# A prologue of two groups ahead of a selective scan, and the last two groups' queries and keys behind it

### What does this kernel compute?

```python
def reference(x, cond, block_tables, kv_lens, ...):          # x: 64 x 64 x 512, f32
    # 1. a matrix per sequence, picked by cond (200 matrices 64 x 64), then a selective scan over the tokens
    z = einsum('bct,bcd->bdt', x, weights[cond])
    x_dbl = einsum('bld,ed->ble', z, x_proj_w)               # 128 columns for delta, 16 of B, 16 of C
    delta = softplus(einsum('blr,dr->bld', x_dbl[..., :128], dt_proj_w) + dt_proj_b)
    dA, dBu = exp(delta[..., None] * A), (delta * z)[..., None] * B[:, :, None, :]
    h = dA_t * h + dBu_t;  y_t = einsum('bdn,bn->bd', h, C_t)      # for every token t: 16 states of 512 channels
    x = x + y + z * D
    # 2. queries, keys and values of x, with RMS norm and rotary tables; new keys and values go into
    #    a paged cache (257 blocks of 16 per sequence, found by block_tables at kv_lens); attention over
    #    the last 256 positions; output projection
    # 3. a router keeps half the tokens of each sequence, a feed-forward 512 -> 2048 -> 512 runs on
    #    those, and its result is added to x at their places
    return x
```

### What was edited?

The empty quarters are gone. Groups 0 and 1 are projected ahead of the first quarter, side by side in two banks; quarters 0 and 1 project groups 2, 3 and 4, 5, and each quarter after that one group. The block ids come by two indirect DMAs from tables that the host lays out by window, in place of 24 compare-and-sum passes, and are spread by TensorE transposes in place of a round trip through DRAM. One range reduction serves both rotary tables: the cosine is made as 1 - 2 sin(x/2)^2, with its last two passes in quarter 1. The constants arrive in two arrays. The take of the last writers (`take_last`) moves behind the start of quarter 0. The queries and keys of groups 30 and 31 are projected in one go into four banks, with their norm and rotation on VectorE instead of GpSimd, keys and values first; GpSimd then gathers sequence 0's new keys and values (`gather_first_new`) ahead of the second block.

```diff
-                self.next_bc = within(-2, 4 * NT - 3)
+                self.next_bc = within(2, 4 * NT - 3)
                 self.next_xt = within(-1, 4 * NT - 3)
                 self.store = within(2, 4 * NT)
-                self.gather = within(-6, NG - 7)
-                self.first = within(-5, NG - 6)
...
-                self.fourth = within(3, NG + 2)
+                self.gather = [4, 5] if s == 0 else [s + 5] if s <= NG - 6 else []
+                self.first = ([2, 3], [4, 5])[s] if s < 2 else [s + 4] if s <= NG - 5 else []
+                self.second = ([], [2, 3], [4, 5])[s] if s < 3 else [s + 3] if s <= NG - 4 else []
+                self.third = within(2, NG - 1)
+                self.fourth = within(3, NG)
                 for q in some:
                     quarter(t, h, q, Parts(t, q))
-            run(-2, 0, [3])
-            for t in range(-1, NT):
+            for t in range(NT):
                 run(t, t % 2)
...
-            def spread_ids():
...
-                sp.dma_start(S["win"], win_t).then_inc(st_blk, 16)
-                sp.dma_start(S["wid"], wid_t).then_inc(st_blk, 16)
-                sp.wait_ge(st_blk, 32)
-                by_slot = S["win"].rearrange("(c j) b -> j c b", j=SC)
-                for j in range(SC):
...
-                sp.dma_start(all_blk, S["win"].rearrange("s b -> (s b)").partition_broadcast(P)).then_inc(ld_blk, 16)
-                sp.dma_start(all_wid, S["wid"].rearrange("s b -> (s b)").partition_broadcast(P)).then_inc(ld_blk, 16)
...
+            for dst, src, landed in ((ints, A["ints"], s_ints), (sheet, A["sheet"], s_sheet),
+                                     (x_pair[0], A["x_pairs"][0], ld_xp[0]), (w_x, A["w_x"], s_wx),
+                                     (x_pair[1], A["x_pairs"][1], ld_xp[1]), (ident, A["ident"], s_ident),
+                                     (w_dt, A["w_dt"], s_wdt)):
+                sp.dma_start(dst[:], src).then_inc(landed, 16)
+            sp.dma_start(later, A["later"]).then_inc(s_later, 16)
+            load_x(2, 0)
+            load_x(3, 1)
+            store_bc(0)
+            store_bc(1)
+            first_bc()
+            sp.dma_start(xt[0][:], A["x_tp"][:, :, 0:SUB]).then_inc(ld_xt[0], 16)
+            sp.wait_ge(c_pe, 4)
+            sp.dma_start(w_qkv[:], A["w_qkv"]).then_inc(s_qkvw, 16)
             quarters(sp, quarter)
...
+            def gather_first_new(b):
+                for i in range(2):
+                    pool.wait_ge(st_kv[i], 16 * NG // 2)
+                pool.wait_ge(ld_old[b], 16 * NKC)
+                for c in range(NKC):
+                    pool.indirect_dma_start(kv_tile(kv_at, b)[:, c, :], None, S["kv_new"],
+                                            bass.IndirectOffsetOnAxis(ap=new_now[b][:, c:c + 1], axis=0),
+                                            bounds_check=NTOK - 1, oob_is_err=False).then_inc(ld_kv[b], 16)
...
             for i in range(2):
                 pool.memset(w_pair[i][:], 0.0).then_inc(zpair_ok, 1)
+            pool.wait_ge(widx_ok, 1)
+            weights(0, 0)
+            weights(1, 1)
+            pool.wait_ge(at_ok, 2)
+            for i, (lo, n, rows) in enumerate(((0, NSLOT, A["table_win"]), (NSLOT, NWC, A["table_own"]))):
+                pool.indirect_dma_start(found_i[:, lo:lo + n], None, rows,
+                                        bass.IndirectOffsetOnAxis(ap=found_at[:, i:i + 1], axis=0)
+                                        ).then_inc(ld_found, 16)
             pool.memset(eps_half[:], -0.5 * EPS).then_inc(zpair_ok, 1)
             pool.memset(three_half[:], 1.5).then_inc(zpair_ok, 1)
+            weights(2, 0)
+            weights(3, 1)
+            pool.memset(placed, 0.0).then_inc(filled, 1)
             pool.wait_ge(zpair_ok, 4)
-            pool.wait_ge(widx_ok, 1)
-            weights(0, 0)
-            pool.memset(placed, 0.0).then_inc(filled, 1)
+            step(0)
+            step(1)
             quarters(pool, quarter)
             for i in range(2):
                 pool.wait_ge(ld_w[i], 16 * NG // 2)
+            for b in range(NKV2):
+                gather_first_new(b)
...
+            def cosines(last):
+                act.wait_ge(c_a, 3 if last else 2)
+                if last:
+                    nc.scalar.activation(cos[:], cos[:], ACT.Identity, scale=-2.0, bias=1.0).then_inc(c_a, 1)
+                else:
+                    nc.scalar.activation(cos[:], cos[:], ACT.Square).then_inc(c_a, 1)
...
+            act.wait_ge(s_sheet, 16)
+            nc.scalar.activation(neg_a[:], a_log, ACT.Exp).then_inc(c_neg, 1)
+            act.wait_ge(zpair_ok, 2)
+            weight_blocks(0)
+            weight_blocks(1)
+            take_u(0)
+            take_u(1)
+            take_x(0)
+            nc.scalar.preload_act_table_set("trig_and_small")
+            take_x(1)
+            sines()
+            for g in range(2):
+                add_bias(g)
+            nc.scalar.preload_act_table_set("natural_log_exp_and_others")
+            for g in range(2):
+                softplus_exp(g)
+                softplus_ln(g)
+            act.wait_ge(zpair_ok, 4)
             quarters(act, quarter)
...
-                chained(v.scalar_tensor_tensor(junk, ids, at, table, ALU.is_equal, ALU.mult, accum_out=to))
...
+            def angles():
+                link(nc.vector.tensor_scalar(pos_f[:], len_f, part, None, ALU.add))
+                link(nc.vector.tensor_tensor(ang.rearrange("p (g f) -> p g f", f=HALF),
+                                             pos_f[:].unsqueeze(2).to_broadcast([P, NG, HALF]),
+                                             inv.unsqueeze(1).to_broadcast([P, NG, HALF]), ALU.mult))
+                link(nc.vector.tensor_scalar(turns, ang, float(1 / (2 * np.pi)), MAGIC, ALU.mult, ALU.add))
                 link(nc.vector.tensor_scalar(turns, turns, MAGIC, None, ALU.subtract))
-                if which:
-                    dve.wait_ge(c_a, 1)
+            def remainders():
                 link(nc.vector.scalar_tensor_tensor(rem, turns, -TWO_PI[0], ang, ALU.mult, ALU.add))
                 link(nc.vector.scalar_tensor_tensor(rem, turns, -TWO_PI[1], rem, ALU.mult, ALU.add))
                 link(nc.vector.scalar_tensor_tensor(rem, turns, -TWO_PI[2], rem, ALU.mult, ALU.add))
-                link(nc.vector.tensor_scalar(rem, rem, shift, 3.1415925, ALU.add, ALU.min))
-                nc.vector.tensor_scalar(rem, rem, -3.1415925, None, ALU.max).then_inc(c_sin, 1)
+                nc.vector.tensor_scalar(rem, rem, 3.1415925, -3.1415925, ALU.min, ALU.max).then_inc(c_sin, 1)
...
+                    v.reduce_sum(last_ss[n][:, 0:w], last_sq[n].rearrange("p (h d) -> p h d", h=w), AX.X
+                                 ).then_inc(dve_ls, 1)
+                    if i:
+                        for out, table, j in ((last_cos[n], cos, 0), (last_sin[n], sin, 1)):
+                            k_table = v.tensor_tensor(
...
+                        then(k_table)
+                    r0, r2, r3, rs = (x[n][:, 0:w] for x in (last_r0, last_r2, last_r3, last_rs))
+                    dve.wait_ge(act_lr, 3 * n + 3)
+                    then(v.tensor_tensor(r2, r0, r0, ALU.mult))
+                    then(v.tensor_tensor(r3, r2, last_mh[n][:, 0:w], ALU.mult))
+                    if not i:
+                        v.scalar_tensor_tensor(qg[p][:, D:QW], r3, 1.5, r0, ALU.add, ALU.mult).then_inc(dve_lk, 1)
+                        continue
+                    then(v.scalar_tensor_tensor(rs, r3, 1.5, r0, ALU.add, ALU.mult))
...
+                    v.tensor_tensor(k_to, k_in, k_by, ALU.add).then_inc(dve_lk, 1)
...
+            covered()
+            angles()
+            dve.wait_ge(ld_found, 32)
+            mark(v.tensor_copy(found, found_i[:]))
+            mark(v.tensor_copy(win_rows.rearrange("p (s o) -> p s o", o=BLOCK),
+                               found_i[0:B, 0:NSLOT].unsqueeze(2).to_broadcast([B, NSLOT, BLOCK])))
+            assert count[0] == C_FOUND
+            remainders()
+            compare_ids()
+            scales()
+            match_ids()
+            place_tokens()
+            prepare(0, 0, 0)
+            times_b(0, 0, 0, 0)
             quarters(dve, quarter)
...
+            def spread_own():
+                pe.wait_ge(c_idx, C_FOUND)
+                for c in range(NWC):
+                    nc.tensor.transpose(all_wid[:, P * c:P * c + P], wid[:, c:c + 1].to_broadcast([P, P]), ident[:])
+                for c in range(NKC):
+                    mm = nc.tensor.transpose(row_blk[:, c, :], win_rows[:, KC * c:KC * c + KC], ident[0:B, 0:B])
+                mm.then_inc(c_pe, 1)
+            def spread_window():
+                for n in range(NSLOT):
+                    mm = nc.tensor.transpose(all_blk[:, B * n:B * n + B], win[0:B, n:n + 1].to_broadcast([B, P]),
+                                             ident[0:B, 0:B])
+                mm.then_inc(c_pe, 1)
...
+            def project_bank(g):
```

(211 more changed lines are left out.)

495 lines of the change are left out of this document (242 added, 253 removed).

### What does the profiler show before the change?

One profiled execution on the slowest core, in us unless ns is written; L12 is line 12 of the kernel. 1 busy time (PEld: TensorE's weight loads), 2 busy tenths in 40 slices (PEclk: granted clock), 3 DMA queues, 4 the chain that ended last, 5 costly groups with the idle time before them and its releaser, 6 DMA issues.

```text
span 1982.6 us, 30310 instructions
## 1 busy us (share of the span) xinstructions
PE 1845.5 (93%) x9416; PEld 1285.9 (65%) x9416; DVE 1464.8 (74%) x2600; ACT 1267.3 (64%) x3979; POOL 1274.1 (64%) x1274
## 2 busy tenths in 40 slices
PE   4779999999999999988589999999999999999998
PEld 3666777777777777666245565666757576665765
DVE  6599999999999999999145565565756556574522
ACT  2667888888888888766345565564746556564621
POOL 2378999999999999988777554454545444550000
PEclk7799999999999999999879999999999999999999
DMA  3423233333233332330477433434343343332021
GB/s 122 179 86 129 113 131 141 140 141 111 106 135 141 140 130 102 114 122 33 125 214 218 124 105 110 120 100 125 109 123 106 102 125 107 109 106 62 29 63 40
DMA packets 135985, 229.83 MB, mean 116 GB/s; under 512 B 33747, under 2 KB 89174, under 8 KB 130962
## 3 DMA queue, kind: packets, MB, share of 16 engines
q1 hardware_dynamic: 101474, 161.71, 23.4%
q0 software_dynamic: 33024, 65.27, 12.2%
q10 hardware_dynamic: 1328, 0.91, 0.2%
HBM read 211.21 MB, written 44.70 MB: 129 GB/s over the span
## 4 chain that ended last, share of the span: by engine, by line
PE 44%; ACT 2%; issue 1%; POOL 1%; DVE 1%; DMA 1%; DVEq 0%; SPq 0%; ACTq 0%; POOLq 0%
PE attn_psum L1768 11%; PE attn_psum L1784 11%; PE attn_psum L1700 4%; PE attn_psum L1687 4%; PE attn_psum L1680 4%; PE attn_psum L1726 3%; PE attn_psum L1671 2%; PE attn_psum L1802 2%; PE attn_psum L1712 1%; PE attn_psum L1661 1%; POOL kv_at L1305 1%; ACT xh L1413 1%; ACT th L1414 1%; DMA kv_at<-kv_scratch,new_now 0%; POOL kv_at L1297 0%
## 5 line engine op out<-in xcount | busy, mean ns | idle before, releaser
L883 DVE TENSOR_TENSOR_SCAN hid<-scan_psum,dbu 128x1024 f32<-128x1024 f32 x256 | 590.5, 2307 | 6.2 <-ACT scan_psum L540 6.2
L1021 PE MATMUL scan_psum<-hid,ident 128*128 128x256 f32 x2048 | 520.7, 386 | 42.1 <-POOL hid L487 42.0
L1021 PEld LDWEIGHTS scan_psum<-hid,ident 128*128 128x128 f32 x2048 | 380.5, 191 | 205.8 <-issue 105.6
L1522 DVE CUSTOM_DVE_ANT_0 prob<-attn_psum,mask 128x336 f32<-128x336 f32 x256 | 119.8, 505 | 289.8 <-PE attn_psum L1680 289.6
L487 POOL TENSOR_TENSOR hid<-hid,kv_at 128x1024 f32<-128x1024 f32 x128 | 306.1, 2404 | 31.4 <-DVE hid L883 30.9
L487 POOL TENSOR_TENSOR hid<-hid,bc 128x1024 f32<-128x1024 f32 x128 | 305.9, 2402 | 25.5 <-DVE hid L883 25.0
L1377 ACT COPY p_t<-attn_psum 112x384 f32<-112x384 f32 x256 | 122.2, 484 | 291.5 <-PE attn_psum L1687 291.5
L1784 PE MATMUL attn_psum<-w,ffn_hid 128*128 128x512 f32 x512 | 239.0, 596 | 4.9 <-DVE y_sb L1587 4.9
L1305 POOL DMA_INDIRECT kv_at<-kv_scratch,new_now x192 | 205.4, 1070 | 58.9 <-issue 58.9
L1768 PE MATMUL attn_psum<-xs_in,w 128*128 128x256 f32 x1024 | 232.6, 381 | 7.5 <-ACT xs_in L1383 6.6
L540 ACT ACTIVATE scan_psum<-kv_at,neg_a 128x252 f32<-128x252 f32 x512 | 211.7, 466 | 18.6 <-DVE hid L883 18.6
(11 more groups left out here) (203 smaller groups left out, 3039.9 us busy)
## 6 DMA issues: line engine op xcount, KB each, us to landing
kv_at<-bc_scratch SPq DMA_DIRECT2D x16, 2048.0 KB, 7.4
bc<-bc_scratch SPq DMA_DIRECT2D x16, 2048.0 KB, 7.4
q_scratch<-qg SPq DMA_DIRECT2D x32, 260.0 KB, 2.0
early<-q_scratch SPq DMA_DIRECT2D x32, 260.0 KB, 3.1
x_pair<-in_x_pairs SPq DMA_DIRECT2D x32, 256.0 KB, 2.9
kv_scratch<-kvg SPq DMA_DIRECT2D x32, 256.0 KB, 2.0
a_scratch<-a_sb SPq DMA_DIRECT2D x32, 256.0 KB, 3.5
w_o<-x_scratch SPq DMA_DIRECT2D x32, 256.0 KB, 4.1
```

The source lines that it names most:

```text
L883: nc.vector.tensor_tensor_scan(hid[:, k % RING, :, :].rearrange("p n t -> p (n t)"), decay[k % 2], dbu[:, k % RING, :, :].rearrange("p n t ...
L1021: mm = nc.tensor.matmul(yc, ident[:], hid[:, k % RING, i, :], start=False, stop=(k % 4 == 3 and i == 3))
```

### How fast was the old version?

| | before |
|---|---|
| time, median of 3 runs | 1984.64 us |
| profiled execution: time, span | 1984.2 us, 1982.6 us |
| mean granted TensorE clock | 0.977 |
| PE, DVE busy | 1845.5 us (93%), 1464.8 us (74%) |
| ACT, POOL busy | 1267.3 us (64%), 1274.1 us (64%) |
| chain that ended last | PE 44%, ACT 2%, others 1% or less |
| recurrence, L883 | x256, 590.5 us, mean 2307 ns, idle before it 6.2 us |

### What happened to the run time?

The kernel now needs 2.2% less time.

The changed kernel takes 1941.75 us (median of 8 runs, 1940.78 to 1942.45) against 1984.77 us before in the same session: a ratio of 0.9784, 95% interval 0.9774 to 0.9795. It is 43.0 us faster.

A forecast was written before the change was run, and what follows sets the result against it. VectorE's gapless scan and the second block were taken to keep their length, so only prologue and tail could shrink: 1984.6 - 38 - 15 + 1 = 1932.6, say 1932 us, 8 in 10 between 1919 and 1947.

The forecast's parts named there:

- One for one: Scan and second block keep their length, so whatever leaves the prologue or tail comes off the end in full.
- The prologue: Before the scan: first recurrence starts near 43 us instead of 81.64, with two groups projected ahead; a gain of 38 us.
- the estimate of 11 us: In the prologue: second group's softplus, table loads, sine passes and the spreading of ids between them add some 11 us.
- The first quarters: Scan, quarters 0 and 1: two groups on ScalarE and TensorE, with VectorE already full, give back 1 us of stalls.
- The tail: Last recurrence to first attention matmul: block ends about 9 us sooner, gather ahead brings about 6 us; 15 us together.
- the gather ahead: Tail: first gather done ahead of the second block brings attention's first matmuls about 6 us closer.
- The sum: Whole kernel: 1984.6 - 38 - 15 + 1 = 1932.6, say 1932 us.
- The other side: Rival for the whole kernel: scan held back as before and tail waiting leave about 1990 us; chance of slower 0.02.
- the ids' indirect DMAs: Rival's first brake: with the crowded quarters, they hold the scan back as much as the empty quarters did.
- crowded first quarters: Rival's second brake: with the ids' DMAs, they hold the scan back as much as the empty quarters did.
- a four-bank tail that waits on VectorE: Rival's third brake, behind the scan: the tail waits on VectorE as it did on GpSimd; no separate size given.

### Why was the prediction right, and where its terms were not?

**The main cause.** The change is 43.0 us faster (1984.77 to 1941.75 us) because the scan, which fills VectorE from its first recurrence to its last, starts at 33.9 us instead of 81.6: 47.7 us. A run in which only this stayed changed, with the tail put back as before, took 1946.56 us, 38.3 us less than before; a run with one stage of the prologue put back ahead of the recurrence started it 7.1 us later and ended 7.6 us later. Two things make the rest: 10.2 us were given back inside the scan, and the tail gave 4.8. How the other 40 us divide among the parts of the prologue was not measured.

**One for one: right.** The prediction held that VectorE's scan and the second block keep their length, so that prologue and tail come off the end. The second block kept its length from the first turn of attention outputs on (947.6 and 947.4 us), and a later first recurrence was paid in full. Only the scan did not keep its length (865.5 and 875.6 us), see below.

**The prologue: right in kind, 9.7 us too small.** It was put at 38 us, from a first recurrence near 43 us (its terms laid end to end even give 45.8). The mis-sized term is the estimate of 11 us, for which the prediction names no rows, for the second group's softplus, the table loads, the sine passes and the spreading of ids. Measured, both groups together took 19.2 us from the first projection to the last softplus, where one took 12.0 us before. Beside the 5.8 us that the prediction took for the second group's two projections, that leaves 1.3 us for all of it: the sine passes and transposes ran largely while another engine had the group, and the products with `w_x` took 2.23 us for the first group and 2.15 for the second instead of 3.74. The granted clock does not explain that, since the profile gives it as 1.00 in both kernels there (15.1 to 19.5 us before, 13.7 to 19.0 after); why they were quicker stays open. The first projection also came 2.75 us sooner (10.21 for 12.96 us).

**The first quarters: the failed step.** The prediction took 1 us of stalls for two groups in quarters 0 and 1. The scan became 10.2 us longer: VectorE idled 10.1 us in it instead of 0.9, all of it between 61 and 142 us, and was busy 1.0 us longer (865.5 for 864.5 us), the writing of the last writers' indices now being among its work there. The prediction looked at the engines' room, and there was room. What it missed is a buffer with two places: with two groups in hand, ScalarE may write group g only when GpSimd has added up group g - 2, and that addition stood behind step 4 of the same quarter. ScalarE waited 4.44 and 4.98 us, and VectorE idled 10.1 us in four places. With these two additions one step earlier and nothing else changed, the idle time fell to 0.4 us, and the kernel took 1934.51 us. TensorE's lower granted clock behind the stalls (told at the end) went away with them; how much of the 10.1 us it made is not shown.

**The tail: a third of its size.** It was put at 15 us: 9 from an earlier end of the block and 6 from the gather ahead. It measured 4.8. Without the gather ahead the block did end sooner (33.5 us after the last recurrence, against 39.7 before), and the four banks alone were worth 6.1 us (1940.46 us, against 1946.56 with the whole tail put back), not 9. The gather ahead then added nothing: with it, the second block starts 4.1 us later, since the first ends only when GpSimd has ended, and the way from there to the first turn of attention outputs is 3.7 us shorter (44.7 for 48.4 us), about the time of the three gathers. The 10 us by which the first attention matmul came closer, counted from the start of the block, bought little: each sequence needs three gathers of old and three of new rows, some 1.25 us each on GpSimd, and TensorE soon waited 4.45 us for a later sequence's keys. The prediction read the first matmul's wait as the limit, and the limit was the queue behind it.

**The sum.** Two errors of opposite sign (9.7 us too little in the prologue, 9.2 too little given back) all but cancel, which is luck; what is left of the miss, 1932 for 1941.75 us, is the tail, 10.2 us too large.

**The other side.** The way to a slower kernel named three brakes: the ids' indirect DMAs, crowded first quarters, and a four-bank tail that waits on VectorE. Only the crowded quarters were there in size, at 10 us, and against 47.7 they could not turn the sign. VectorE waited 0.76 us for the ids, and the store of the last keys and values 1.9 us for VectorE; what the tail lacked, it lacked for the reasons above.

### What carries over to other kernels?

When two items of a pipeline are put where one was, count the places of every buffer between the engines, not only the engines' free time: find who frees the place, and behind what that instruction stands in its queue. Moving the freeing instruction one step earlier was worth 7.2 us here, without one instruction more. And when a first instruction is brought forward, look for the next wait behind it before the gain is booked: in a queue that feeds at a fixed pace, only the pace or its start counts.

### What did the hardware show that was not expected?

In the run with the two additions one step earlier, a VectorE product with both operands in SBUF, the memory of the engines' tiles (L936), that started 0.07 us after a GpSimd product of 2.35 us took 2.84 us instead of 0.67 and ended 0.56 us after it. A second one, started at 114.34 us beside a GpSimd addition that ran until 114.76, took 0.99 us and ended 0.57 us after that. VectorE's other product (L927), with one operand in PSUM, the memory that TensorE's results go to, took its usual 1.20 us though it too started behind a GpSimd instruction: at 80.44 us in the changed kernel, beside an addition that ran from 79.60 to 80.87. The Trainium skill, page "SBUF — State Buffer", section "Who interferes with whom", says that a VectorE instruction with two SBUF inputs contends with a GpSimd instruction that reads SBUF, and one with at most one SBUF input, outside the 2-port performance modes, does not; the trace agrees, 2.84 instead of 0.67 us for the one, 1.20 us either way for the other.

With GpSimd's gather as the last work of the first block, the second block began 4.4 us after that gather was issued (943.62 to 947.99 us), though SyncE had been done for 5.2 us; without it, the block began at 943.90 us. What GpSimd does in the 4.4 us, the profile does not show.

TensorE's granted clock was 0.90 to 0.94 in the stretches with the stalls. It was 0.50, the lower of its two levels (1.2 GHz, against 2.4), from 84 to 88 us and from 114 to 118 us; TensorE had stood still for 5.31 us up to 83.28 us, in a wait for ScalarE, and then for 4.8 us up to 115.6 us. It stayed at 1.00 in the run with the additions one step earlier, where TensorE's longest wait there was 2.0 us. The stalls thus cost TensorE clock too, though VectorE sets the pace there.
